# First attention: spreading the reciprocal roots of queries and keys by two FP16 products instead of one FP32 product

## What was changed

The spread of the roots is done with FP16 operands. The root is split into an FP16 high part and a low part (root minus high part), both are widened by an FP16 0/1 mask, and each of the four spread products becomes two accumulated FP16 matmuls with an FP16 0/1 matrix. The two widened FP16 parts lie where the one FP32 tile lay. Gamma no longer stands in the matrix; it is the per-partition scale of the ScalarE operation that added beta. In the list of root steps, 14 become 17. In the set-up, GpSimd's four multiplications by gamma become one copy to FP16, two broadcast loads of gamma go, 16 small loads of gamma per head come, and VectorE copies the mask to FP16.

```diff
+        spread16 = sb("spread16", [P, 4, SH], F16)
-        head_back = sb("head_back", [P, 4, P])
+        head_back16 = sb("head_back16", [P, 4, P], F16)
+        gamma = sb("gamma", [P, 2])
...
         ROOT_POOL, ROOT_DVE = 14, 11
+        ROOT_Q = ROOT_POOL + 3
...
+        two_parts = lambda a: a.bitcast(F16).rearrange("p (x n) -> p x n", x=2)
+
+        def widen_half(e, wide, r, scratch, steps, done):
+            parts, wide = two_parts(scratch), two_parts(wide.rearrange("p k j -> p (k j)"))
+            e.wait_ge(steps, done)
+            e.tensor_copy(parts[:, 0, :], r).then_inc(steps, 1)
+            e.wait_ge(steps, done + 1)
+            e.tensor_tensor(parts[:, 1, :], r, parts[:, 0, :], ALU.subtract).then_inc(steps, 1)
+            for x in range(2):
+                if x:
+                    e.wait_ge(steps, done + 2)
+                e.tensor_tensor(wide[:, x, :].rearrange("p (k j) -> p k j", k=4), spread16[:, :, :],
+                                parts[:, x, :].unsqueeze(1).to_broadcast([P, 4, SH]), ALU.mult).then_inc(steps, 1)
+
+        def spread_half(pe, out, chosen, wide):
+            wide = two_parts(wide.rearrange("p k j -> p (k j)"))
+            for x in range(2):
+                m = pe.matmul(out, chosen, wide[:, x, :], start=(x == 0), stop=(x == 1))
+            return m
...
-                for i, v in enumerate((q_gamma, k_gamma)):
-                    sp.dma_start(gain[:, i, :], v.rearrange("(a d) -> a d", a=1).to_broadcast([P, DH])).then_inc(s["gain"], 16)
...
-                for i, v in enumerate((q_beta, k_beta)):
+                for i, (dst, v) in enumerate(((beta, q_beta), (beta, k_beta), (gamma, q_gamma), (gamma, k_gamma))):
                     for h in range(HC):
-                        sp.dma_start(beta[h * DH:(h + 1) * DH, i:i + 1], v.rearrange("(p a) -> p a", a=1)).then_inc(s["w_in"], 16)
+                        sp.dma_start(dst[h * DH:(h + 1) * DH, i % 2:i % 2 + 1], v.rearrange("(p a) -> p a", a=1)).then_inc(s["w_in"], 16)
...
-                p.wait_ge(s["gain"], 32)
-                for k in range(4):
-                    hb = head_back[:, k, :].rearrange("p (h d) -> p h d", d=DH)
-                    p.tensor_tensor(hb, hb, gain[:, k // 2, :].unsqueeze(1).to_broadcast([P, HC, DH]), ALU.mult).then_inc(s["cst"], 1)
+                p.tensor_copy(head_back16[:, :, :], head_back[:, :, :]).then_inc(s["cst"], 1)
...
+                v.wait_ge(s["bcast"], 6)
+                v.tensor_copy(spread16[:, :, :], spread_in[:, :, :]).then_inc(s["bcast"], 1)
...
             def qbc(self, pe, a, k):
-                pe.wait_ge(s["qroot"], ROOT_POOL * (a + 1))
+                pe.wait_ge(s["qroot"], ROOT_Q * (a + 1))
...
-                pe.matmul(bank[b][:, 0:T], head_back[:, k, :], qwide[:, :, :].rearrange("p j n -> p (j n)"),
-                          start=True, stop=True).then_inc(s["qbc"], 1)
+                spread_half(pe, bank[b][:, 0:T], head_back16[:, k, :], qwide[:, :, :]).then_inc(s["qbc"], 1)
...
-                    act.activation(qc[:, k, :], qc[:, k, :], ACT.Identity, bias=beta[:, k // 2:k // 2 + 1]).then_inc(s["qa"], 1)
+                    act.activation(qc[:, k, :], qc[:, k, :], ACT.Identity, scale=gamma[:, k // 2:k // 2 + 1], bias=beta[:, k // 2:k // 2 + 1]).then_inc(s["qa"], 1)
...
-                root_steps(e, False, qve[:, :], qrs[:, :], qnt[:, :], s["qroot"], ROOT_POOL * a)
-                e.wait_ge(s["qroot"], ROOT_POOL * (a + 1) - 1)
-                widen(e, qwide[:, :, :], qrs[:, :]).then_inc(s["qroot"], 1)
+                root_steps(e, False, qve[:, :], qrs[:, :], qnt[:, :], s["qroot"], ROOT_Q * a)
+                widen_half(e, qwide[:, :, :], qrs[:, :], qnt[:, :], s["qroot"], ROOT_Q * (a + 1) - 4)
```

More of the change, by code:

```diff
@@ L314, in fused_block @@
         tsq = in_xl[:, KD * NTI:2 * KD * NTI].rearrange("p (g c n) -> p g c n", g=2, c=KD)
-        gain = sb("gain", [P, 2, DH], scope=ph)
         heads = [lnw[k][:, :, :].rearrange("p c t -> p (c t)")[:, 0:4 * P].rearrange("p (k f) -> p k f", k=4) for k in ("xc", "sq", "xn", "z")]
         quarter = sb("quarter", [P, 4], scope=ph)
+        head_back = sb("head_back", [P, 4, P], scope=ph)
         wmean = sb("wmean", [P, KD, 2 * H], scope=ph)
@@ L324, in fused_block @@
         pb = [ps(f"pb{i}", [P, 512], scope=ph) for i in range(8)]
-        s = semaphores("x0", "x1", "x2", "gain", "wq_in", "wm", "wc", "wcp", "wlo", "zero_q", "zero",
+        s = semaphores("x0", "x1", "x2", "wq_in", "wm", "wc", "wcp", "wlo", "zero_q", "zero",
                        "tok_in", "txt_in", "w_in", "bcast", "cst", "stats", "mv", "sd", "rstd", "xn",
@@ L365, in _ @@
                 sp.dma_start(b1_sb[:, :], b1.rearrange("(c p) -> p c", p=P)).then_inc(s["w_in"], 16)
-                for i, v in enumerate((q_beta, k_beta)):
+                for i, (dst, v) in enumerate(((beta, q_beta), (beta, k_beta), (gamma, q_gamma), (gamma, k_gamma))):
                     for h in range(HC):
-                        sp.dma_start(beta[h * DH:(h + 1) * DH, i:i + 1], v.rearrange("(p a) -> p a", a=1)).then_inc(s["w_in"], 16)
-                sp.wait_ge(s["w_in"], 16 * (5 + 2 * HC))
+                        sp.dma_start(dst[h * DH:(h + 1) * DH, i % 2:i % 2 + 1], v.rearrange("(p a) -> p a", a=1)).then_inc(s["w_in"], 16)
+                sp.wait_ge(s["w_in"], 16 * (5 + 4 * HC))
             @block.gpsimd
@@ L404, in _ @@
                 p.wait_ge(s["cst"], 24)
-                p.wait_ge(s["gain"], 32)
-                for k in range(4):
-                    hb = head_back[:, k, :].rearrange("p (h d) -> p h d", d=DH)
-                    p.tensor_tensor(hb, hb, gain[:, k // 2, :].unsqueeze(1).to_broadcast([P, HC, DH]), ALU.mult).then_inc(s["cst"], 1)
-                p.wait_ge(s["cst"], 28)
+                p.tensor_copy(head_back16[:, :, :], head_back[:, :, :]).then_inc(s["cst"], 1)
+                p.wait_ge(s["cst"], 25)
                 n = 0
@@ L946, in q_variance @@
                 if a:
-                    v.wait_ge(s["qroot"], ROOT_POOL * a)
+                    v.wait_ge(s["qroot"], ROOT_Q * a)
                 v.tensor_scalar(qve[:, :], bank[1][:, 0:SH], -0.5, -0.5 * EPS, ALU.mult, ALU.add).then_inc(s["qve"], 1)
```

## The program it belongs to

```python
def _L0_attn_ref(x, w_qkv, w_proj, q_gamma, q_beta, k_gamma, k_beta):
    def _layernorm(t, gamma, beta):
        m = t.mean(axis=-1, keepdims=True)
        var = ((t - m) ** 2).mean(axis=-1, keepdims=True)
        return (t - m) * jax.lax.rsqrt(var + EPS) * gamma + beta
    qkv = (x @ w_qkv).reshape(B, S, 3, H, Dh)          # Dh = 16, H = 16
    q, k, v = ...
    q = _layernorm(q, q_gamma, q_beta)                 # over the 16 values of one head
    k = _layernorm(k, k_gamma, k_beta)
    att = jax.nn.softmax(jnp.einsum('bhsd,bhtd->bhst', q, k) / math.sqrt(Dh), axis=-1)
    out = jnp.einsum('bhst,bhtd->bhsd', att, v)
    return out @ w_proj
...
h = _L0_tok_ref(x, ...)
h = jnp.concatenate([h, txt], axis=1)                  # 16 x 164 x 256
h = h + _L0_attn_ref(_layernorm(h), ...)
h = h + _L0_ffn_ref(_layernorm(h), ...)
h = h + _L1_attn_ref(_layernorm(h), ...)
h = h + _L1_ffn_ref(_layernorm(h), ...)
```

## Baseline

| | before |
|---|---|
| median of 3 runs | 994.47 us (986.81 to 994.93) |
| profiled execution, own time | 995.42 us |
| its span | 993.6 us |
| mean granted TensorE clock | 0.875 of full |
| PE busy | 789.4 us (79%) |
| DVE busy | 674.7 us (68%) |
| ACT busy | 504.4 us (51%) |
| POOL busy | 396.3 us (40%) |
| chain that ended last, by engine | PE 39%, DVE 24%, issue 10%, ACT 7%, POOL 5% |
| line 743 (spread products) on that chain | 3% |

### Profiler output for the unedited kernel

The page is one execution under the profiler, slowest core; times in us unless marked ns, Lnnn a source line. Parts: engine busy times, 40 slices in busy tenths (PEclk is TensorE's granted clock), DMA queues, the critical chain, the costliest instruction groups (busy, mean ns, idle before and its releaser), DMA issues.

```text
span 993.6 us, 19173 instructions
## 1 busy us (share of the span) xinstructions
PE 789.4 (79%) x6984; PEld 480.2 (48%) x6984; DVE 674.7 (68%) x1536; ACT 504.4 (51%) x1066; POOL 396.3 (40%) x625
## 2 busy tenths in 40 slices
PE   0665668898788888887799897687799888979896
PEld 0443234554454545543465575353455455435564
DVE  7856555766768667574367667868877888886443
ACT  1212343556466465545444465365676675555554
POOL 9400531345355543321435456222342333235653
PEclk9987587799999999767799899696977997589998
DMA  8000243034041340400000016251453134000111
GB/s 231 1 0 1 96 75 63 15 57 104 9 70 29 42 70 2 69 2 1 1 1 2 1 45 114 92 84 41 69 82 56 46 65 55 2 1 15 28 29 42
DMA packets 65342, 44.91 MB, mean 45 GB/s; under 512 B 10368, under 2 KB 63936, under 8 KB 65248
## 3 DMA queue, kind: packets, MB, share of 16 engines
q1 hardware_dynamic: 65248, 43.68, 21.9%
HBM read 30.05 MB, written 13.43 MB: 44 GB/s over the span
## 4 chain that ended last, share of the span: by engine, by line
PE 39%; DVE 24%; issue 10%; ACT 7%; POOL 5%; SPq 1%; DMA 1%; POOLq 0%; DVEq 0%; ACTq 0%
PE bank L815 6%; DVE rden L1006 6%; PE bank L799 5%; PE bank L724 5%; DVE pr L995 4%; POOL r L1584 4%; PE bank L1282 4%; PE bank L758 3%; PE bank L778 3%; PE bank L836 3%; DVE nd L1003 3%; PE bank L246 2%; DVE rown L1008 2%; PE bank L743 2%; PE bank L1297 2%
## 5 line engine op out<-in xcount | busy, mean ns | idle before, releaser
L799 PE MATMUL bank<-qs,ks 114*128 114x164 f16 (+1 forms) x1024 | 160.8, 262 | 29.5 <-ACT pr L891 17.8
L815 PE MATMUL bank<-pr,vp 82*32 82x164 f32 x2048 | 143.5, 358 | 12.7 <-ACT pr L894 12.4
L969 DVE TENSOR_REDUCE mx<-bank 82x3 f32<-82x492 f32 (+1 forms) x192 | 113.3, 605 | 52.9 <-PE bank L758 51.7
L891 ACT ACTIVATE pr<-bank 82x328 f32<-82x328 f32 x256 | 106.1, 437 | 63.2 <-PE bank L799 61.1
L799 PEld LDWEIGHTS bank<-qs,ks 114*128 114x128 f16 (+1 forms) x1024 | 85.8, 106 | 104.5 <-ACT pr L891 32.4
L995 DVE TENSOR_SCALAR pr<-bank 82x328 f32<-82x328 f32 x256 | 112.7, 487 | 34.1 <-PE bank L799 33.9
L1045 POOL TENSOR_TENSOR ol<-on,oh 128x164 f16<-128x164 f32 x64 | 31.8, 497 | 210.5 <-ACT oh L928 210.5
L894 ACT ACTIVATE pr<-pr 82x1312 f32<-82x1312 f32 x64 | 83.0, 1297 | 40.2 <-DVE pr L995 39.7
L758 PE MATMUL bank<-ks,qs 112*128 112x164 f16 x512 | 74.5, 254 | 17.4 <-DVE mx L969 15.9
L1006 DVE RECIPROCAL rden<-nd 128x164 f32<-128x164 f32 x64 | 75.4, 1178 | 2.2
L1039 POOL TENSOR_TENSOR qkl<-qc,qkh 128x328 f16<-128x328 f32 x64 | 51.7, 808 | 61.9 <-ACT qkh L882 60.9
(11 more groups left out here) (242 smaller groups left out, 1678.3 us busy)
## 6 DMA issues: line engine op xcount, KB each, us to landing
qs<-bounce SPq DMA_DIRECT2D x112, 82.0 KB, 3.3
ks<-bounce SPq DMA_DIRECT2D x112, 82.0 KB, 4.0
bounce<-qkh SPq DMA_DIRECT2D x32, 164.0 KB, 2.2
bounce<-qkl SPq DMA_DIRECT2D x32, 164.0 KB, 2.8
out<-r SPq DMA_DIRECT2D x8, 320.0 KB
tx<-in_txt SPq DMA_DIRECT2D x4, 512.0 KB, 5.8
r<-in_L_ffn_w SPq DMA_DIRECT2D x2, 1024.0 KB, 6.8
xs<-in_x SPq DMA_DIRECT2D x3, 576.0 KB, 7.6
```

Source lines behind the costliest of these rows:

```text
L799: m = pe.matmul(self.expb[g % self.ER][:, kt * S:(kt + 1) * S], ks_flat[par][0:self.KX, k0:k0 + P], qs[par][hh][0:self.KX, c * JJ + jj, bb ...
L815: m = pe.matmul(self.avb[c][32 * jj:32 * jj + 32, hh * S:(hh + 1) * S], vp[par][:, bb, kt, c * JJ + jj, hh, :], pr[:, t % PR, jj, kt * S:( ...
L891: act.activation(pr[:, t % PR, jj, :], self.expb[g % self.ER][0:SH, 0:T], ACT.Exp, scale=DH ** -0.5).then_inc(s["ex"], 1)
L969: v.tensor_reduce(mx[:, bb, qt, 8 * hh + p0:8 * hh + p0 + n], self.maxb[u % 2][0:SH, 0:n * S].rearrange("p (h k) -> p h k", h=n), AX.X, AL ...
```

## Measured

New time over old: 1.0042, so close to no change.

The changed kernel takes 998.18 us (median of 20 runs, 991.92 to 1000.77) against 994.42 us before (986.81 to 996.47): ratio 1.0042, 95% interval 1.0026 to 1.0057. It is slower by some 4 us. The profiled execution took 997.59 us.

The account below looks back on a forecast made before the run. VectorE's unbroken work was taken to bound the loop tiles, with little TensorE product time on the path. Five full-clock tiles 1, first loop tile 1, before the loop 1: 3 us saved, 994.5 to 991.5 us, range 983 to 997.

Parts of the forecast that it names:

- TensorE gets back 15 to 20 us of work: 32 spread products on TensorE: each falls from about 0.96 (0.79 where pieces overlap) to 0.31 us, 15 to 20 us altogether.
- the 0.155 us per FP16 piece: Spread products: full-clock price of one FP16 matmul of 328 columns, taken as 1.86/12 us.
- Little of that is on the path: Loop tile: third product waits 0.98 us and TensorE again 0.24 us for VectorE's scalings; faster first products only lengthen the wait.
- The strongest way to the other side: Loop tiles that had full clock: idler TensorE gets a lower clock, matmuls lengthen, 1000 us; no separate chance given.
- The other rival: Line 743's 3% of the chain is really worth its share: 15 us, giving 979 us; no separate chance given.
- The five full-clock tiles gain 0.2 us each, the first loop tile 1 us: Loop tiles: five at full clock save 0.2 us each, the first, at a lower clock, 1 us.
- the piece price of 0.585 us: First loop tile: each FP32 piece of a spread product takes 0.585 us at a lower clock, 1.17 for two.
- About 1 us saved before the loop: Ahead of the loop: 2.3 us saved on eight pieces, about 0.4 on a first product, VectorE adds about 0.9 per tile; net about 1.
- The set-up, counted as zero: Set-up of the kernel: the change there was taken to cost or save nothing, 0 us.
- GpSimd's longer root is hidden: First loop tile's roots on GpSimd: some 1.6 us added fits in a gap of over 5 us before use.

## Looking back

### Why the prediction failed

The prediction was 991.5 us (983 to 997), a gain of 3 us; the measured 998.18 us is a loss of some 4 us.

The main cause, as runs show it: two losses, neither of which stands in the sum. The FP16 products free TensorE time in a place where TensorE then waits for VectorE, the granted clock falls to half behind that idle time, and the matmuls that follow are slow: between 201 and 410 us the clock was 0.92 of full instead of 0.99. And ScalarE's affine step became 0.091 us longer in a stretch in which ScalarE had become the limit. In the profiled execution the clock is the larger part: the last loop tiles repeat every 42.11 to 43.11 us against 41.05 to 41.07 before, and every 41.29 us when filler matmuls hold the clock up (the kernel before repeats every 41.06 us with them). So 0.24 us of the 1.0 to 2.1 us lost per tile stay, and the rest, 0.8 to 1.8 us, goes with the clock.

The median times, each part by itself and with 14 or 18 filler matmuls per tile in TensorE's idle places, which hold the clock up:

| | gamma not at the affine step | gamma at the affine step |
|---|---|---|
| FP32 product (left: the kernel before) | 994.42 us | 996.61 us |
| FP16 product (right: the changed kernel; left: gamma left out) | 998.25 us | 998.18 us |
| FP32 product, with fillers | 988.97 us | 992.83 us |
| FP16 product, with fillers | 988.57 us | 991.56 us |

The filled medians 988.97 and 991.56 us were measured side by side, and 988.57 and 992.83 us at another time, when the kernel before took 993.30 us instead of 994.40. Differences between the two pairs are good to some 2 us and no finer.

- *TensorE gets back 15 to 20 us of work.* Too much. A product went from 0.79 to 0.44 us at full clock (the 0.155 us per FP16 piece is the rate in a run of twelve matmuls; a pair by itself takes longer). In the profiled executions the busy time of all 32 products fell from 27.3 to 18.3 us, by 9 us.
- *Little of that is on the path, the first two products only lengthen the wait ahead of the third.* Right, and shown: that wait grew from 0.98 to 1.65 us. With half of the FP16 product left out altogether the kernel took 998.22 us, no less than with it.
- *The strongest way to the other side: TensorE, idle longer, is granted a lower clock, 1000 us.* This is what happened. It had no weight in the sum, 1000 us lies outside the range of 983 to 997, and as a loss of some 0.6% it isn't even in the 0.06 given to losses of over 1%. That the clock is a cause and not a companion is shown by the fillers: matmuls that compute nothing, put where TensorE waits, took the changed kernel from 998.18 to 991.56 us, and its clock between 201 and 410 us from 0.92 to 0.97. Not all of these 6.6 us are the loss of the change: the kernel before gains 5.4 us from fillers, outside those tiles, where its clock was low as well (0.79 to 0.87 in the first loop tile, 0.71 to 0.81 between 410 and 500 us). With fillers the FP16 product costs nothing that can be seen (988.57 against 988.97 us, 991.56 against 992.83 us); without them it costs 3.8 us when gamma is left out (998.25 against 994.42 us).
- *The other rival: the spread products' share of the chain, given as 3%, is worth 15 us, 979 us.* It did not happen. The page of the kernel before gives that line 2% of the chain.
- *The five full-clock tiles gain 0.2 us each, the first loop tile 1 us.* This is the step that failed: 2 of the 3 us forecast, where the five tiles in fact lost some 5 us (from 1.2 us ahead at the first loop tile to 4.1 us behind at the sixth). It took the granted clock as it was, which fell from 0.99 to 0.92, and it put ScalarE's new scale at nothing without a reason. The scale costs 0.091 us each time (0.558 to 0.649), four times per tile, in an unbroken run of ScalarE work. The product's gain itself was sized about right: at full clock a tile repeats every 41.05 us before, 41.41 with gamma at the affine step alone, 40.90 with the FP16 product alone and 41.29 with both: the product gains 0.12 to 0.15 us and the scale costs 0.36 to 0.39 us. The Trainium skill, in "ScalarE: Activation LUTs", section "What ACT_TABLE_LOAD costs", says that each per-partition pointer operand adds about 93 ns to an activation; the 91 ns here agree. In the first loop tile, the piece price of 0.585 us was read from a chain row that starts 0.21 us after the pair does; the timeline has 1.38 us for the pair before and 0.76 us after. No gain shows there: the way to the next tile's first product took 39.15 us instead of 38.73.
- *About 1 us saved before the loop.* Right in size: from the first projection to the second tile's last scaling it took 30.2 us instead of 31.3. That the first spread product of the loop starts 1.2 us earlier (187.33 against 188.55 us) says less: 1.0 us of it was there at that first projection, and with the FP32 product and gamma at the affine step the same product started at 186.67 us. The set-up, counted as zero, was isolated by no run.
- *GpSimd's longer root is hidden.* Right: the FP16 kernel without gamma and with fillers, which has the whole longer chain, is level with the kernel before with such help (988.57 and 988.97 us). In the trace of the changed kernel the widening for the first loop tile ends at 183.2 us and the first spread product starts at 187.33.

The two losses don't add: alone they cost 3.8 and 2.2 us, together 3.8. The 2.2 us of the scale alone hold some clock too: in the profiled execution of that kernel, its slowest, the clock between 201 and 410 us was 0.96. With the clock held up, the scale costs 3.0 us on the FP16 product and 3.9 us on the FP32 one by the table, and 0.39 and 0.36 us per tile. So how the 4 us of the medians divide between clock and ScalarE depends on what is taken away first, and is left at that. What also stays open is why the kernel before, which has 1.66 us of idle time at step 17, kept its full clock there in the profiled execution, while a kernel with every FP16 product issued twice lost it there behind 1.55 us and took 1001.34 us.

### What to carry to other kernels

Before counting a shorter matmul as a gain, see what TensorE does with the time: if it only waits longer for another engine, the time is not gained and the granted clock of the matmuls behind the wait is at risk; a filler matmul in that wait is a cheap test, and here it was also worth more than the change (994.42 to 988.97 us on the kernel before). Price every operand that an edit adds on each engine, also where the instruction count stays the same: one per-partition scale cost 0.091 us, and four of them in a row on the engine that sets the stretch outweighed the FP16 product's gain per tile.

### What the runs showed of the hardware that was not expected

In the changed kernel, 1.65 us of idle time ahead of the third product and 1.51 us at step 17 were followed by stretches of 6.5 to 7 us with a mean clock of 0.58 and 0.63 of full. The length of the idle time alone did not decide it: the kernel before kept a clock of 1.00 behind 1.66 us at step 17, and the changed kernel with fillers ahead of the third product only kept 1.00 behind 1.5 us there in its fastest execution. With fillers in both places the clock from 201 to 410 us was 0.97. GpSimd gains little from FP16 operands (0.752 instead of 0.821 us for the 128x328 product with a mask), VectorE more (0.321 instead of 0.500 us).
